# A chunked delta-rule recurrence: the output and the next state taken straight from v and the state instead of through u

**Trace summary.** How to read it: one execution, slowest core, us unless ns; L and a number is a source line. 1 busy time by engine, 2 the same in 40 slices (tenths; PEclk the granted TensorE clock), 3 DMA queues, 4 the chain that set the end, 5 groups by cost and what they waited for, 6 DMA issues and landing times.

```text
span 1216.6 us, 21442 instructions
## 1 busy us (share of the span) xinstructions
PE 1188.6 (98%) x6994; PEld 1036.0 (85%) x6994; DVE 933.6 (77%) x1858; ACT 687.0 (56%) x1436; POOL 587.5 (48%) x630
## 2 busy tenths in 40 slices
PE   6899999999999999999999999999999999999995
PEld 4788888888888888888888888888888888888884
DVE  8777887777887777887777887777887777877752
ACT  6655556655456655556655556655556655556641
POOL 3653545453545453545454545554545554445531
PEclk9999999999999999999999999999999999999996
DMA  5111110111110111110111110111110111110000
GB/s 193 36 44 53 44 53 20 49 43 52 43 52 18 51 43 52 43 52 17 52 43 52 43 52 17 52 43 52 43 52 17 52 43 52 43 52 34 34 18 18
DMA packets 29796, 55.39 MB, mean 46 GB/s; under 512 B 2384, under 2 KB 3024, under 8 KB 29776
## 3 DMA queue, kind: packets, MB, share of 16 engines
q1 hardware_dynamic: 28800, 54.53, 12.4%
q10 hardware_dynamic: 976, 0.60, 0.2%
HBM read 38.35 MB, written 16.78 MB: 45 GB/s over the span
## 4 chain that ended last, share of the span: by engine, by line
PE 96%; DVE 2%; ACT 1%; issue 1%; POOL 0%; POOLq 0%; DVEq 0%
PE f_ps L1112 62%; PE u_ps L1112 13%; PE a_ps L1112 5%; PE s_ps L1324 4%; PE x_ps L1285 3%; PE f_ps L1146 2%; PE a_ps L1280 2%; PE b_ps L1112 2%; PE b_ps L1252 1%; PE a_ps L1252 1%; PE b_ps L1292 1%; PE f_ps L1166 1%; PE x_ps L1268 1%; DVE z L933 0%; DVE bn L813 0%
## 5 line engine op out<-in xcount | busy, mean ns | idle before, releaser
L942 DVE TENSOR_TENSOR ypick<-x_ps,pick 128x256 f32<-128x256 f32 x192 | 80.4, 419 | 161.0 <-PE x_ps L1285 161.0
L403 POOL TENSOR_TENSOR v_lo<-v,v_hi 128x512 fp32r<-128x512 f32 x64 | 96.4, 1507 | 218.5 <-ACT v_hi L496 218.5
L853 DVE SCALAR_TENSOR_TENSOR mix<-xt,rest_mu,mix 128x256 f32<-128x256 f32 x128 | 172.5, 1388 | 0.7 <-ACT mix L496 0.7
L417 POOL TENSOR_TENSOR actT_lo<-act,actT_hi 128x512 fp32r<-128x512 f32 x64 | 91.4, 1429 | 149.8 <-ACT actT_hi L626 149.8
L1112 PE MATMUL f_ps<-xkT_hi,wfk_lo 128*128 128x256 f32 x512 | 151.8, 297 | 0.0
L1112 PE MATMUL f_ps<-xkT_hi,wfk_hi 128*128 128x256 f32 x512 | 144.9, 283 | 0.0
L1112 PE MATMUL f_ps<-xkT_lo,wfk_hi 128*128 128x256 f32 x512 | 144.9, 283 | 0.0
L423 POOL TENSOR_TENSOR o<-o,g 128x512 f32<-128x512 f32 x64 | 88.2, 1378 | 83.1 <-DVE o L988 83.1
L496 ACT ACTIVATE turn<-a_ps 128x256 f32<-128x256 f32 x192 | 73.2, 381 | 88.5 <-PE a_ps L1280 88.5
L1112 PE MATMUL f_ps<-wr_hi,xrT_lo 128*128 128x512 f32 x256 | 111.6, 436 | 0.0
L496 ACT ACTIVATE u_hi<-u_ps 128x512 fp32r<-128x512 f32 x64 | 38.3, 599 | 129.1 <-PE u_ps L1112 129.1
(11 more groups left out here) (188 smaller groups left out, 3532.1 us busy)
## 6 DMA issues: line engine op xcount, KB each, us to landing
x_in<-x SPq DMA_DIRECT2D x32, 512.0 KB, 3.3
x_res<-x SPq DMA_DIRECT2D x32, 512.0 KB, 4.2
out<-o SPq DMA_DIRECT2D x64, 256.0 KB, 2.0
stage<-Wv_t SPq DMA_DIRECT2D x2, 512.0 KB, 7.6
g<-Wfk_t SPq DMA_DIRECT2D x2, 512.0 KB, 11.4
x_res<-Wfv_t SPq DMA_DIRECT2D x2, 512.0 KB, 14.3
gate_r<-Wr_t SPq DMA_DIRECT2D x1, 512.0 KB, 12.2
o<-Wr_t SPq DMA_DIRECT2D x1, 512.0 KB, 13.1
```

Source lines behind the costliest of these rows:

```text
L403: nc.gpsimd.tensor_tensor(v[t.par][1][:, j], v32, v[t.par][0][:, j].bitcast(F32), ALU.subtract).then_inc(v_lo, 1)
L417: nc.gpsimd.tensor_tensor(actT[1][:, half], act32[:, half], actT[0][:, half].bitcast(F32), ALU.subtract).then_inc(act_lo, 1)
L853: last = V.scalar_tensor_tensor(own[:, c], xt[:, c, 0:TT], rest_mu[:, mu, c:c + 1], own[:, c], ALU.mult, ALU.add)
L942: V.tensor_tensor(ypick, x_ps[:, 0:C].unsqueeze(1).to_broadcast([P, 2, C]), pick[:, i - 1], ALU.mult).then_inc(picked, 1)
```

**Starting point.**

- time, median of 3 runs: 1218.08 us (1217.44 to 1220.02)
- the profiled execution: its own time, span of its trace: 1218.36 us, 1216.6 us
- mean granted TensorE clock: 0.991
- TensorE matmul (PE) busy: 1188.6 us, 98% of the span, 6994 instructions
- TensorE weight load (PEld) busy: 1036.0 us, 85%
- VectorE (DVE) busy: 933.6 us, 77%
- ScalarE (ACT) busy: 687.0 us, 56%
- GpSimd (POOL) busy: 587.5 us, 48%
- share of PE in the chain of work that ended last: 96%

**Reference program.**

```python
# h = layernorm(xn) * gamma + beta; keys, queries (64 wide) and values (512 wide) are linear in h
def step(W, qkv):
    q_t, k_t, v_t = qkv
    y_t = jnp.einsum('bds,bs->bd', W, q_t)
    pred = jnp.einsum('bds,bs->bd', W, k_t)
    err = pred - v_t
    W = W - TTT_LR * err[:, :, None] * k_t[:, None, :]
    return (W, y_t)
_, ys = jax.lax.scan(step, W0, (qs, ks_, vs))        # s = xn + y

r = jax.nn.sigmoid(jnp.einsum('btc,dc->btd', xr, W_r))
k = jnp.einsum('btc,dc->btd', xk, W_k)
out = r * jnp.einsum('btc,dc->btd', jnp.square(jax.nn.relu(k)), W_v)   # g = silu(out)
```

**Change tried.** The unknown u is no longer made. In its place, per tile:

- `outputs_and_keys` multiplies the scaled inverse of each chunk with three 64-column blocks side by side, masked queries (two blocks) and keys: 6 products of 192 columns, into the bank of y. ScalarE (three copies) and VectorE (two operations) cut the result into halves, `bg`.
- `through_keys` multiplies the keys with `bg`, on top of one product that puts the queries in place: 7 products of 256 columns. ScalarE and VectorE cut the result into `qg`.
- `s_and_y` then takes y and the next state of each chunk directly from v (with `bg`) and from the state (with `qg`): 5 products of 512 columns for y and 5 for the state. `more(p)` leaves out the state's products in the last chunk of the last tile.

`outputs_and_keys` stands one dense `v_half` earlier than `tk` stood, `through_keys` stands where `u_and_qs(p, 0)` stood, and where `u_and_qs(p, 1)` stood there is nothing. The learning rate is folded into the inverse instead of into v.

```diff
-        kn = [sb(f"kn{i}", [P, J, 5 * DS], F32R) for i in range(2)]
+        ak = [sb(f"ak{i}", [P, J, 9 * DS], F32R) for i in range(2)]
+        AT_HI, AT_LO = slice(0, 3, 2), slice(1, 4, 2)
+        ATK_HI, ATK_LO = slice(0, 5, 2), slice(1, 6, 2)
+        K_HI, K_LO, K_LO2, K_HI2 = 4, 5, slice(5, 7), slice(7, 9)
+        K_HILO, K_LOHI = slice(4, 6), slice(6, 8)
...
-        tT = halves("tT", [P, J, C])
-        kp = sb("kp", [P, J, C], F32R)
+        inv = halves("inv", [P, J, C])
+        bg = halves("bg", [P, J, 2 * C])
+        qg = sb("qg", [P, 2, J, C], F32R)
+        fold = sb("fold", [P, P], F32R)
...
-        u = halves("u", [P, D])
...
-        u_ps = pb("u_ps")
-        y_ps = u_ps
+        y_ps = pb("y_ps")
...
+        def more(p):
+
+            return not (isinstance(p.pair, int) and p.off == NT - 1)
...
-                copy(tT[0][:, 0], ypick[:, 0])
+                    act.wait_ge(bg_mm, p.nth(1, 0))
+                copy(inv[0][:, 1], ypick[:, 1], scale=-LR)
                 act.wait_ge(yT_mm, p.nth(1, 1))
-                copy(tT[0][:, 1], b_ps[:, 0:C]).then_inc(t_hi, 1)
-
-            def kp_high(p):
-                act.wait_ge(kp_mm, p.nth(1, 1))
-                copy(kp, b_ps[:, 0:J * C].rearrange("p (j q) -> p j q", j=J), scale=-LR).then_inc(kp_hi, 1)
-
-            def u_high(p, j):
-                act.wait_ge(u_mm, p.nth(J, j + 1))
-                if j or not (isinstance(p.pair, int) and p.off < 1):
-                    act.wait_ge(y_mm, p.nth(J, j))
-                copy(u[0], u_ps).then_inc(u_hi, 1)
+                copy(inv[0][:, 0], b_ps[:, 0:C], scale=-LR).then_inc(t_hi, 1)
+
+            def bg_high(p):
+                act.wait_ge(bg_mm, p.nth(1, 1))
+                made = y_ps[:, 0:J * 3 * DS].rearrange("p (j q) -> p j q", j=J)
+                own = bg[0]
+                copy(own[:, :, 0:C], made[:, :, 0:C])
+                for k in range(2):
+                    last = copy(own[:, :, C + k * DS:C + (k + 1) * DS], made[:, :, C:C + DS])
+                last.then_inc(bg_hi, 1)
+
+            def qg_high(p):
+                act.wait_ge(qg_mm, p.nth(1, 1))
+                copy(qg, b_ps.rearrange("p (k j q) -> p k j q", k=2, j=J)).then_inc(qg_hi, 1)
...
                     kqT_copy(t, 0)
                     kqT_copy(t, 1)
+                if prev:
+                    bg_high(p)
+                if main:
                     v_high(t, 0)
-                if prev:
-                    kp_high(p)
-                    u_high(p, 0)
-                if main:
                     at_high(t)
+                if prev:
+                    qg_high(p)
+                if main:
                     v_high(t, 1)
...
-                if prev:
-                    u_high(p, 1)
...
-                rest(tT[1][:, 0], ypick[:, 0], tT[0][:, 0])
-                rest(tT[1][:, 1], b_ps[:, 0:C], tT[0][:, 1]).then_inc(t_lo, 1)
-
-            def kp_low(p):
-                dve.wait_ge(kp_hi, p.nth(1, 1))
+                for j, whole in ((1, ypick[:, 1]), (0, b_ps[:, 0:C])):
+                    last = V.scalar_tensor_tensor(inv[1][:, j], whole, -LR, inv[0][:, j].bitcast(F32),
+                                                  ALU.mult, ALU.subtract)
+                last.then_inc(t_lo, 1)
+
+            def bg_low(p):
+                dve.wait_ge(bg_hi, p.nth(1, 1))
+                made = y_ps[:, 0:J * 3 * DS].rearrange("p (j q) -> p j q", j=J)
+                hi, lo = bg
+                rest(lo[:, :, 0:C], made[:, :, 0:C], hi[:, :, 0:C])
+                pairs = [m[:, :, C:2 * C].rearrange("p j (k e) -> p j k e", k=2) for m in (lo, hi)]
+                rest(pairs[0], made[:, :, C:C + DS].unsqueeze(2).to_broadcast([P, J, 2, DS]), pairs[1]).then_inc(bg_lo, 1)
+
+            def qg_low(p):
+                dve.wait_ge(qg_hi, p.nth(1, 1))
                 low = slice(DS, 2 * DS)
-                V.scalar_tensor_tensor(kp[low], b_ps[low, 0:J * C].rearrange("p (j q) -> p j q", j=J), -LR,
-                                       kp[low].bitcast(F32), ALU.mult, ALU.subtract).then_inc(kp_lo, 1)
-
-            def u_low(p, j):
-                dve.wait_ge(u_hi, p.nth(J, j + 1))
-                rest(u[1], u_ps, u[0]).then_inc(u_lo, 1)
+                rest(qg[low], b_ps[low].rearrange("p (k j q) -> p k j q", k=2, j=J), qg[low]).then_inc(qg_lo, 1)
...
                 if prev:
-                    kp_low(p)
+                    bg_low(p)
...
                 if prev:
-                    u_low(p, 0)
+                    qg_low(p)
...
+            V.tensor_tensor(fold.rearrange("p (k e) -> p k e", k=2),
+                            ident[:, 0:DS].unsqueeze(1).to_broadcast([P, 2, DS]),
+                            ident[:, DS:P].unsqueeze(1).to_broadcast([P, 2, DS]), ALU.add).then_inc(fold_done, 1)
...
-            def tk(p):
+                    pe.wait_ge(qg_lo, p.nth(1, 0))
+                nc.tensor.transpose(b_ps[:, 0:C], ypick[:, 0], ident).then_inc(yT_mm, 1)
+
+            def outputs_and_keys(p):
 
                 pe.wait_ge(t_lo, p.nth(1, 1))
+                pe.wait_ge(at_lo, p.nth(1, 1))
+                if not (isinstance(p.pair, int) and p.off < 1):
+                    pe.wait_ge(y_add, p.nth(J, 0))
+                rows = blocks(p.par)
+                for j in range(J):
+                    last = split_mm(y_ps[:, j * 3 * DS:(j + 1) * 3 * DS], cut(inv, ALL, j),
+                                    (rows[:, j, ATK_HI], rows[:, j, ATK_LO]), True, True)
+                last.then_inc(bg_mm, 1)
+
+            def through_keys(p):
+
+                pe.wait_ge(bg_lo, p.nth(1, 1))
+                if isinstance(p.pair, int) and p.off < 1:
+                    pe.wait_ge(fold_done, 1)
                 if p.off < NT - 1:
                     pe.wait_ge(kqT_ev, (p + 1).nth(J, 1))
+
+                def add(out_, lhsT, rhs, start=False):
+                    return nc.tensor.matmul(out_, lhsT, rhs, start=start, stop=False, skip_group_check=True)
+
+                add(b_ps[:, 0:J * C].rearrange("p (j q) -> p j q", j=J), fold, kqT[:, :, KQT_Q[p.par]], start=True)
+                places = b_ps.rearrange("p (k j q) -> p k j q", k=2, j=J)
+                rows = ak[p.par]
                 for j in range(J):
-                    rows = kn[p.par][:, j]
-                    last = split_mm(b_ps[:, j * C:(j + 1) * C], (rows[:, 0:2 * DS], rows[:, 2 * DS:4 * DS]),
-                                    cut(tT, ALL, j), True, True)
-                last.then_inc(kp_mm, 1)
-
-            def u_and_qs(p, j):
+                    hi, lo = rows[:, j, 7 * DS:9 * DS], rows[:, j, 5 * DS:7 * DS]
+                    whole, part = (m[:, j].rearrange("p (k q) -> p k q", k=2) for m in bg)
+                    add(places[:, :, j], lo, whole)
+                    add(places[:, :, j], hi, whole)
+                    last = add(places[:, :, j], hi, part)
+                last.then_inc(qg_mm, 1)
+
+            def s_and_y(p, j):
 
                 if j == 0:
-                    pe.wait_ge(kp_lo, p.nth(1, 1))
+                    pe.wait_ge(qg_lo, p.nth(1, 1))
                     pe.wait_ge(v_lo, p.nth(J, 2))
                 if j or not (isinstance(p.pair, int) and p.off < 1):
+                    pe.wait_ge(sc_lo, p.nth(J, j))
+                if j:
                     pe.wait_ge(y_add, p.nth(J, j))
-                    pe.wait_ge(sc_lo, p.nth(J, j))
-                split_mm(u_ps, cut(tT, ALL, j), cut(v[p.par], ALL, j), True, False)
-                mm(u_ps, kp[:, j], s_hi[p.par], False, False)
-                mm(u_ps, kp[:, j], s_lo[p.par], False, True).then_inc(u_mm, 1)
-
-            def s_and_y(p, j):
-
-                pe.wait_ge(u_lo, p.nth(J, j + 1))
-                mm(y_ps, kqT[:, j, KQT_Q[p.par]], s_hi[p.par], True, False)
-                mm(y_ps, kqT[:, j, KQT_Q[p.par]], s_lo[p.par], False, False)
-                rows = kn[p.par][:, j]
-                for w, m in ((0, 0), (1, 0), (0, 1)):
-                    last = nc.tensor.matmul(s_ps[p.par], rows[:, 2 * w * DS:2 * (w + 1) * DS], u[m],
-                                            start=False, stop=False, skip_group_check=True)
-                last.then_inc(s_mm, 1)
-                pe.wait_ge(at_lo, p.nth(1, 1))
-                split_mm(y_ps, cut(at[p.par], ALL, j), u, False, True).then_inc(y_mm, 1)
+
+                def add(lhsT, rhs):
+                    return nc.tensor.matmul(s_ps[p.par], lhsT, rhs, start=False, stop=False, skip_group_check=True)
+
+                mm(y_ps, qg[:, 0, j], s_hi[p.par], True, False)
+                mm(y_ps, qg[:, 0, j], s_lo[p.par], False, False)
+                hi, lo = cut(v[p.par], ALL, j)
+                if j == 0 or more(p):
+                    add(qg[:, 1, j], s_hi[p.par])
+                    add(qg[:, 1, j], s_lo[p.par])
+                    add(bg[1][:, j, C:2 * C], hi)
+                    add(bg[0][:, j, C:2 * C], hi)
+                    add(bg[0][:, j, C:2 * C], lo).then_inc(s_mm, 1)
```

(97 more changed lines are left out.)

**Predicted.** TensorE, busy for 98% of the span, was taken as the bound. Products -15, new wait +25 and end -4.5 gave about +6 us, so 1224 us; about 1213 us if the wait is partly hidden, up to 1236 us if 192 columns cost more.

**Outcome.** The edit hardly moved the run time (+0.26%).

The changed kernel took 1220.33 us (median of 20 runs, 1219.07 to 1221.54), the kernel before 1217.5 us beside it. The ratio is 1.0026, with a 95% interval of 1.002 to 1.0032: 2.8 us slower. The forecast of 1224 us, 6 us above the 1218.08 us that the kernel before took in its first three runs, had the sign right and the size more than twice too large.

What follows compares the result with a forecast made beforehand.

Steps and rivals of the forecast that it cites:

- TensorE bounds a middle step, and a new wait counts in full: Middle steps: TensorE, busy for 98% of the span, bounds the kernel, so every column and every new wait counts.
- The wait costs 0.75 to 0.9 us a step, 25 us: Between level-2 doubling and level-3 coupling: TensorE idles for VectorE's pick, 0.75 to 0.9 us including refill, 25 us over 31 steps.
- The way to the other side that was named: At the pick's wait: drain hides part, half a microsecond or less is paid, about 1213 us; strongest alternative, no chance given.
- The products save 0.5 us a step, 15 us: Recurrence of a tile: products fall from 6.65 to 6.1 to 6.2 us, saving 15 us over 31 steps.
- the fear that they cost more than those of 256: Six 192-column products per tile: if dearer than 256 columns, the kernel is slower still, up to 1236 us; no chance given.
- The end saves 4 to 5 us: Last step: two trips of u and 11 products go, longer bg and qg trips return about 2.8 us; 4 to 5 saved.
- The sum: Whole kernel: -15 for products, +25 for the wait, -4.5 at the end, about +6 us, so 1224 us.
- The other engines' new halves are ready in time: Middle steps: the new halves of bg and qg should be ready in time, behind dense pieces; no wait counted.

**Why the prediction was right on the sign and wrong on the size.**

The main cause of the outcome: the change took away the products that had covered VectorE's pick between the level-2 doubling and the level-3 coupling, and TensorE, before never idle in a middle step, now loses 0.79 us there in each step, 24.5 us over 31 steps. That ate up the 0.60 us a step (18.6 us) of products saved, and more than the 5 us saved at the end could make good. With the same arithmetic, but a dense product moved into that gap and one of ScalarE's copies moved ahead so that it isn't late, the kernel took 1199.46 us, 21 us less than the changed kernel and 1.5% less than the kernel before. The step of the prediction that failed is the size of the products' saving, 15 us forecast and 18.6 us measured, between two large terms that nearly cancel.

- **TensorE bounds a middle step, and a new wait counts in full.** Right. The chain before held no other engine in a middle step; after, it holds 0.44 us of VectorE's pick. In the kernel before, the gap made on purpose (coupling right behind the doubling) made it 33 us slower, 1.11 us a step, of which 0.79 us is the gap and about 0.3 us a second wait, for the halves of u.
- **The wait costs 0.75 to 0.9 us a step, 25 us.** Right: 0.79 us, 24.5 us over 31 steps. Of it 0.52 us is recorded idle time, and 0.27 us refill: the two products behind the pause take 0.49 us instead of 0.22. The way to the other side that was named, that half a microsecond or less would be paid as the drain hides a part, did not happen: the pick begins 0.26 us after the doubling does, takes 0.42 us, and the coupling starts 0.06 us behind it.
- **The products save 0.5 us a step, 15 us.** Too small, and this is the term that failed. The recurrence fell from 6.63 to 6.05 us, and by the distance of steps 0.60 us were saved, 18.6 us. The 20 products of 512 columns took 4.56 us, 0.228 each, where 0.232 was taken from one group of five in the kernel before (its 26 took 6.01 us, 0.231 each); the 6 products of 192 columns cost 0.65 us, near the 0.62 us of six with 128 columns, so the fear that they cost more than those of 256 did not come true; and the four products of keys with keys and queries, which the sum left out, took 0.47 us in place of 0.53. A tenth of a microsecond is under 2% of the recurrence, and 31 steps make 3 us of it, more than the whole effect: +10 us forecast for the steps, 24.5 - 18.6 = +5.9 us measured.
- **The end saves 4 to 5 us.** Right in its sum, 4.9 us (from the last transposition of an inverse to the end 25.1 us before, 20.2 us after), and partly by luck. The work on v and the state fell by 9.3 us (16.2 to 6.9), not by the 7.3 us of two trips of u and 11 products; ahead of it the longer trips and 7 more products (13 for 6, not 8 more) gave 3.8 us back, and the part behind TensorE's last product 0.6 us, against 2.8 us forecast. The 0.43 us taken for a product of 512 columns is what it costs at half the clock (granted 0.50), with 0.23 us at 1.00; the changed kernel ran its last five products at 1.00 again.
- **The sum.** The forecast's terms give +5.5, rounded to 6. Measured, steps and end give +5.9 - 4.9 = +1.0 us, while the profiled spans differ by 1.9 us and the medians by 2.8 us. Had the forecast had its own terms right, it would have come to +1.0 us, 1.8 us too low. Of these 1.8 us, 0.9 us lie ahead of the first full step (60.1 us before, 61.0 after). There the profiled execution after ran its first products of 256 columns 0.21 us apart, where the one before took 0.12 us, and the granted clock between 30 and 40 us was 0.66 in place of 0.83 (TensorE was busy for 7.4 and 7.5 of these 10 us). The kernel before with its coupling moved, whose first step has the same order, also ran them 0.21 us apart and reached that point at 61.0 us, so this need not be the change's. The other 0.9 us is that the profiled execution before (1218.36 us) was slower than the median of its kernel (1217.5 us), while the one after was not (1220.34 to 1220.33 us). Why the medians differ by 1.8 us more than steps and end explain stays open.
- **The other engines' new halves are ready in time.** Right for the order as it was: no wait for `bg` or `qg` appears in a middle step. But how near the other engines are was not seen. When the output and state products of the second chunk (2.3 us) were put into the gap, the wait of 0.79 us vanished and 0.74 us came back as two others, on ScalarE's copy for level 4 and VectorE's gating operation (`g`): 1222.37 us, no gain. When ScalarE's copy was then moved ahead, TensorE waited for VectorE instead and the kernel took 1230.87 us. Only with a dense product of 1.4 us in the gap was time won: 1209.98 us, and 1199.46 us with ScalarE's transposed copy moved ahead of two squares.

**What to carry to other kernels.**

Before taking work out of a saturated engine's queue, look at what that work was covering: products worth 1.16 us stood between a result and its use by way of another engine, and their removal exposed 0.79 us. When two opposite terms of 15 and 25 us nearly cancel, each has to be read over all its pieces of a step and not from one group, or only the sign is forecast. And fill a gap with a piece that shifts the dependent work little (here 1.4 us of work gained 10 us and 2.3 us of work gained nothing); after each filling, look for the next wait, as the in-order queues of the other engines may hand the time back elsewhere.

**What the runs showed of the hardware.**

- Products of 128x128 weights with 192 columns are nearly as cheap as those with 128: six took 0.65 us against 0.62, and 12 of 256 columns 1.44 us, so 0.103, 0.108 and 0.120 us each. Between 128 and 256 columns the number of columns hardly set the price here; at 512 columns it was 0.23 us.
- A wait of TensorE cost more than its recorded idle time: 0.27 us of refill came on top each time (the coupling 0.49 for 0.22 us, two products of y 0.73 for 0.46, six dense products 1.66 for 1.39).
- A VectorE subtraction of 128x512 with both inputs in SBUF took 0.68 us apart from GpSimd's large operations and 1.2 to 1.8 us beside them.
- A ScalarE copy moved ahead of two other ScalarE operations, with nothing else altered, made a kernel 8.5 us slower (1222.37 to 1230.87 us).
